# Perceiver, second cross attention: scores of two heads issued together late in the period, maximum moved behind the turns

**Profiler page.** How to read it: one execution, slowest core, us unless ns; L and a number is a source line. 1 busy time by engine, 2 the same in 40 slices (tenths; PEclk the granted TensorE clock), 3 DMA queues, 4 the chain that set the end, 5 groups by cost and what they waited for, 6 DMA issues and landing times.

```text
span 1699.4 us, 43250 instructions
## 1 busy us (share of the span) xinstructions
PE 1482.4 (87%) x17177; PEld 960.3 (57%) x17177; DVE 1186.7 (70%) x2629; ACT 1052.9 (62%) x2118; POOL 790.7 (47%) x749
## 2 busy tenths in 40 slices
PE   4898898889888966885999999999999999984799
PEld 2565565556655644773455555555555555554698
DVE  3687888888888875525677777777777777774433
ACT  1687787778787872431666666666666666661365
POOL 2687777777777870000444444444444444450000
PEclk9999999999999996898999999999999999996799
DMA  7678878887888776531989999899899898973496
GB/s 202 125 164 171 156 161 175 158 162 164 173 165 164 149 124 220 207 115 23 174 163 163 156 151 173 158 162 163 151 162 164 162 166 156 151 120 110 146 329 223
DMA packets 736508, 275.35 MB, mean 162 GB/s; under 512 B 667994, under 2 KB 725812, under 8 KB 736052
## 3 DMA queue, kind: packets, MB, share of 16 engines
q1 hardware_dynamic: 736308, 272.59, 78.1%
HBM read 92.57 MB, written 12.98 MB: 62 GB/s over the span
## 4 chain that ended last, share of the span: by engine, by line
PE 53%; DVE 15%; ACT 11%; issue 10%; DMA 8%; POOL 2%; SPq 0%; DVEq 0%; POOLq 0%; ACTq 0%
PE ps_ring L1444 13%; PE ps_o L1521 10%; DMA probsT<-expert_w 6%; PE ps_s L1484 5%; PE ps_o L1650 5%; DVE probsT L955 4%; PE ps_s L1492 3%; PE ps_s L1622 3%; DVE vals L955 3%; ACT vals L783 2%; PE ps_s L1401 2%; PE ps_ring L1395 2%; PE ps_o L1444 2%; ACT kT L810 2%; DVE O L1023 2%
## 5 line engine op out<-in xcount | busy, mean ns | idle before, releaser
L1444 PE MATMUL ps_ring<-w,ctxT 128*128 128x512 f16 (+1 forms) x1848 | 363.5, 333 | 22.3 <-DVE kT L969 8.1
L982 DVE CUSTOM_DVE_ANT_0 masked_s<-ps_s,pad,neg 128x896 f32<-128x896 f32 x224 | 256.8, 1147 | 77.4 <-issue 55.0
L1444 PEld LDWEIGHTS ps_ring<-w,ctxT 128*128 128x128 f16 x1848 | 160.9, 98 | 177.8 <-issue 26.7
L718 POOL CAST expert_w<-probs 128x896 f16<-128x896 f32 x112 | 104.3, 931 | 305.7 <-ACT probs L810 305.7
L783 ACT ACTIVATE vals<-ps_ring 128x256 f16<-128x256 f32 (+1 forms) x254 | 121.1, 477 | 196.8 <-PE ps_ring L1444 163.8
L810 ACT ACTIVATE probs<-masked_s,neg 128x896 f32<-128x896 f32 x224 | 233.8, 1044 | 5.0 <-DVE neg L982 4.5
L720 POOL TENSOR_TENSOR expert_w<-probs,expert_w 128x896 f16<-128x896 f32 x112 | 211.8, 1891 | 9.0
L955 DVE SCALAR_TENSOR_TENSOR vals<-ps_ring,vals 128x256 f16<-128x256 f32 (+1 forms) x254 | 137.4, 541 | 93.1 <-ACT vals L783 92.2
L1521 PE MATMUL ps_o<-probsT,vals 128*32 128x128 f16 (+1 forms) x6328 | 163.4, 226 | 40.4 <-DMA probsT<-expert_w 30.3
L1521 PEld LDWEIGHTS ps_o<-probsT,vals 128*32 128x32 f16 (+1 forms) x6328 | 141.6, 106 | 73.3 <-issue 67.7
L955 DVE SCALAR_TENSOR_TENSOR probsT<-ps_ring,probsT 128x384 f16<-128x384 f32 (+1 forms) x224 | 135.8, 617 | 11.2 <-ACT probsT L783 10.5
(11 more groups left out here) (360 smaller groups left out, 2833.1 us busy)
## 6 DMA issues: line engine op xcount, KB each, us to landing
expert_w<-in_L_ffn_W_dram SPq DMA_DIRECT2D x32, 1024.0 KB, 6.3
third<-in_ctx_dram SPq DMA_DIRECT2D x14, 896.0 KB, 6.9
kept_ctxT<-ctxT SPq DMA_DIRECT2D x14, 896.0 KB, 8.5
expert_w<-in_L_ffn_W_in_dram SPq DMA_DIRECT2D x8, 1024.0 KB, 6.8
expert_w<-in_L_ffn_W_out_dram SPq DMA_DIRECT2D x8, 1024.0 KB, 6.0
ctxT<-kept_ctxT SPq DMA_DIRECT2D x14, 512.0 KB, 5.2
ctxT<-kept_ctxT SPq DMA_DIRECT2D x14, 384.0 KB, 4.2
probsT<-expert_w SPq DMA_TRANSPOSE x168, 4.2
```

Source lines behind the costliest of these rows:

```text
L718: pool.tensor_copy(hi, whole(L, h)).then_inc(L.lead, 1)
L982: dve.tensor_tensor_reduce(masked_s[:, n, :], ps_s[:, 1024 * n:1024 * n + BLK], added, 1.0 if L.masked else -1.0, neg[:, (m + 2) % 3, h:h ...
L1444: ins = pe.matmul(dst, ctxT[:, x, c, t * P:(t + 1) * P], w16[:, c, y, half * w:(half + 1) * w], start=i == 0, stop=i == len(passes) - 1 an ...
```

**Timings so far.**

- time before, median of 3: 1703.25 us (1698.12 to 1705.79)
- the profiled execution: 1701.17 us, span 1699.4 us
- busy share of the span: PE 87%, DVE 70%, ACT 62%, POOL 47%

**Task.**

```python
x = x + _L1_xattn_ref(_layernorm(x, axis=-1), ctx_1024, Wq, Wkv, Wm, Wo, ...)
# inside it, for each of 16 heads of width 64
q = split_heads(x @ Wq)                    # 128 queries
k, v = split(ctx @ Wkv)                    # 12,544 keys, and 128 more of x itself
weights = softmax(q @ k.T * scale)         # over all keys
out = (weights @ v) merged over the heads, @ Wo + bo
```

**Change tried.** In the second cross attention alone, TensorE no longer makes the scores of head h at the start of period h. At the end of every even period, behind the projection and the turns, it makes the scores of heads h and h+1 together: first the products over the full 128 rows of both heads, then those over 64 rows of both. VectorE's maximum of head h moves from the start of period h to behind the trailing halves of that period; the factor multiplication (`rescale`) is ahead of it too, and the addition to the outputs stays behind it. The first cross attention is as before.

```diff
# VectorE
-                if h < HEADS:
+                if h < HEADS and L is L0:
                     maximum(L, b, m, h, kind)
                 for g in groups:
...
                     if g[0] == "natural":
                         half, t, following = L.natural_at(h)
                         natural(L, L.slot(m, half + 2 * following), half, t, L.at(b, g), L.high_at(b, g))
+                if h < HEADS and L is L1:
+                    maximum(L, b, m, h, kind)
                 if h % 8 == L.added_at and last_half:
# TensorE
+            def scores_of_two(b, first, kind):
+
+                if first % 8 == 0:
+                    pe.wait_ge(L1.keys_in[first // 8], 16 * 4 * (b + 1))
+                two = (first, first + 1)
+                keys = lambda h, rows_of, t0, t1: kT_half[h // 8][rows_of, t0:t1, h % 8, :]
+                for h in two:
+                    if h >= 2 or kind != "first":
+                        pe.wait_ge(L1.negmax, b * HEADS + (h - 1))
+                    for t0, t1 in RANGES:
+                        pe.matmul(ps_s[:, 1024 * (h % 2) + t0 * P:1024 * (h % 2) + t1 * P], q16[:, h, 0, :],
+                                  keys(h, slice(0, P), t0, t1), start=True, stop=False)
+                for h in two:
                     for r in (1, 0):
                         t0, t1 = RANGES[r]
                         rows_of = slice(64 * r, 64 * r + 64)
...
+                        ins = pe.matmul(ps_s[:, 1024 * (h % 2) + t0 * P:1024 * (h % 2) + t1 * P], q16[rows_of, h, 1, :],
+                                        keys(h, rows_of, t0, t1), start=False, stop=True)
+                    ins.then_inc(L1.scores, 1)
...
-                if h < HEADS:
-                    scores(L, b, h, kind)
+                if h < HEADS and L is L0:
+                    scores(b, h, kind)
...
+                if h < HEADS and L is L1 and h % 2 == 0:
+                    scores_of_two(b, h, kind)
                 if group is not None:
                     weighted(L, b, m, h, group)
```

More of the change, by code:

```diff
@@ L1464, in turn_keys, with scores @@
                 filled(L, at, ins)
-            def scores(L, b, h, kind):
+            def scores(b, h, kind):
                 n = h % 2
[L1468 to L1472, removed]
+                x = h // L0.heads_per_turn
+                if h % 2 == 0:
                     if h >= 4:
-                        out_of_ring(L, [L.at(b, ("keys", x))])
+                        out_of_ring(L0, [L0.at(b, ("keys", x))])
@@ L1475, in scores @@
                     elif kind == "first":
-                        out_of_ring(L, [L.at_first(("keys", x))])
+                        out_of_ring(L0, [L0.at_first(("keys", x))])
                     else:
-                        out_of_ring(L, [L.at(b - 1, ("keys", x))])
+                        out_of_ring(L0, [L0.at(b - 1, ("keys", x))])
                 if h >= 2 or kind != "first":
-                    pe.wait_ge(L.negmax, b * HEADS + (h - 1))
-                dst = ps_s[:, 1024 * n:1024 * n + BLK]
+                    pe.wait_ge(L0.negmax, b * HEADS + (h - 1))
@@ L1483, in scores @@
                 for t0, t1 in RANGES:
[L1484 to L1487, removed]
+                    ins = pe.matmul(ps_s[:, 1024 * n + t0 * P:1024 * n + t1 * P], q16[:, h, 0, :],
+                                    kT[:, x % 4, t0 * P:t1 * P], start=True, stop=True)
@@ new lines, in scores @@
+                ins.then_inc(L0.scores, 1)
+            def scores_of_two(b, first, kind):
[10 more added lines that the diff above has]
+                for h in two:
@@ L1491, in scores @@
                         rows_of = slice(64 * r, 64 * r + 64)
-                        ins = pe.matmul(dst[:, t0 * P:t1 * P], q16[rows_of, h, 1, :],
-                                        kT_half[h // 8][rows_of, t0:t1, h % 8, :], start=False, stop=True)
-                ins.then_inc(L.scores, 1)
+                        ins = pe.matmul(ps_s[:, 1024 * (h % 2) + t0 * P:1024 * (h % 2) + t1 * P], q16[rows_of, h, 1, :],
+                                        keys(h, rows_of, t0, t1), start=False, stop=True)
+                    ins.then_inc(L1.scores, 1)
             def weighted(L, b, m, h, g):
```

**Estimate beforehand.** The prediction took TensorE to bound the second cross attention before and a serial loop per head after. The loop's 208 us on top of 1703 gave 1911 us, with TensorE's saving hidden; range 1865 to 1970 us.

**Outcome.**

| | before | after |
|---|---|---|
| time, median | 1703.73 us (1698.12 to 1705.79) | 1894.87 us (1884.53 to 1899.06) |
| profiled execution, span | 1699.4 us | 1891.2 us |
| first to last maximum of the second cross attention | 709.3 us | 899.5 us |
| one block of 16 heads, steady state | 51.93 us | 65.24 us (of 12 blocks ten took 65.2, two 66.5) |

What follows compares the result with a forecast made beforehand.

Steps and rivals of the forecast that it cites:

- TensorE set the pace: Second cross attention before the change: TensorE bounds it, 224 heads in 708 us, 3.16 us a head or 50.6 a block.
- serial loop: Second cross attention, each head: maximum, exponentials, leading copy, trailing copies and next maximum run in series; 208 us more over 14 blocks.
- The links of the loop: Maximum to exponentials 1.19 us, exponentials 1.04, leading to trailing copy 0.63, trailing copies 1.68 for three, 0.62 for one.
- four periods with an extra operation: Four periods of each block, with a factor product or output addition, add an estimated 0.65 us each: 62.9 becomes 65.5 us.
- the sum: Second cross attention: plain and turn periods plus four extra operations make 65.5 us a block, 916 us over 14 blocks.
- TensorE's work to fit into the loop's time: Second cross attention: TensorE's 50.6 us of work a block fit into the loop's 65.5 us.
- 14 full blocks of 65.5 us: Second cross attention after the change: 14 blocks at 65.5 us make 916 us, 208 more than before.
- TensorE's saving: Paired scores in the second cross attention: halving a 0.14 us excess saves an estimated 16 us, hidden behind the loop.
- The clock: TensorE's clock might fall as it idles, making the time higher than 1911 us; the range leans upward to 1970 us.

**Why the prediction was right in its mechanism and 16 us too high.**

**What bound the kernel before, and what binds it now.** I held that TensorE set the pace of the second cross attention before, at 3.16 us a head, and that the late maximum would close a serial loop in each period (one head's share of a block): VectorE's maximum of the scores, ScalarE's exponentials, its leading copy of what TensorE put in a PSUM bank, VectorE's trailing copies of the same banks, the next maximum. That is so. In the second cross attention TensorE was busy 680 of 709.5 us before and 694 of 888 after, and VectorE and ScalarE now wait for each other in nearly every period (172 and 171 waits in 10.7 blocks of 16). The main cause of the 191 us is the order on ScalarE: the exponentials of head h-1 stand ahead of the copies of period h, so a maximum that stands behind those copies' trailing halves makes the next period's copies wait for it. With the same late scores and late maximum, and the exponentials moved behind the leading copies, the kernel took 1713.4 us instead of 1894.9. With the maximum alone moved, and the scores as before, it took 1929.7 us.

**The links of the loop.** Sized from rows of the kernel before: a plain period 3.48 us, one with turns 4.54, one with turns and no projection 3.92. Measured: 3.46, 4.52 and 3.92. The lengths of a loop's links could be read here from a trace in which the loop was not yet closed.

**The step that was wrong: four periods with an extra operation.** I counted 0.65 us for each factor multiplication and for each addition to the outputs on VectorE, four in a block. The factor multiplication is in the loop and cost 0.59 us (4.52 to 5.11). The addition stands behind the maximum and runs while ScalarE takes the exponentials; it cost 0.07 us, not 0.65, so the sum had about 16 us too much in 28 additions. Putting it ahead of the maximum made the kernel 26 us slower, 18 of them in its own two periods.

**What the sum left out.** I took TensorE's work to fit into the loop's time everywhere. It does not behind the factor products, where TensorE turns the factors that correct the outputs to a new maximum, twice in a block. There TensorE has waited 2.66 us for one of the ring of PSUM banks that VectorE's trailing copies free, and in 15 of 26 cases its clock then fell to the lower level for a few microseconds, so that it ended the next projection late and the period took about 4.8 us instead of 3.46. In the other 11, after the same wait, the clock stayed up and the period took 3.46. That is 1.3 us each, some 20 us in all, and it hid the term above: the steady block came out at 65.24 us where I had 65.5. That closeness is luck, as two errors of opposite sign cancelled.

**The step that made the 16 us.** I took 14 full blocks of 65.5 us, 916 us (the product is 917), and set them against a measured 708 us, in which the last block was shorter. From first to last maximum the stage takes 899.5 us after, as the last block holds fewer projections: its 15 intervals are 49.7 us. Like with like, a steady block grew by 13.3 us, not by the 14.9 that I compared, and from maximum to maximum the stage by 190 us instead of 208.

**TensorE's saving.** I held it to be an estimated 16 us and hidden. It is hidden. Its size is 0.23 us a pair, 26 us, as two heads take 1.39 us against 0.81 for one. I had it too small because I took the rate of the projection from the length of its group, 1.47 us, while the 0.81 us went from start to start. From start to start the six products took 1.30 us before:

```profile
1119.34 1.47 PE L1444 MATMUL ps_ring<-w,ctxT 128*128 128x512 f16 x6
1120.64 0.60 PE L1395 MATMUL ps_ring<-ident,kT 128*128 128x128 f32 x4
```

By that rate the 1408 columns take 0.60 us and half of the excess is 0.11 us a head, 24 us in all. Weight loading stands idle 0.37 us ahead of a 64-row product that follows one over all 128 rows, 224 times before and 112 times after. The Trainium skill, "TensorE: Matmul & The Clock Gate", section "Part 3: Packing small matmuls", says that weights load under running products only where the row groups differ. The 0.37 us fit that, the projection does not: its six products, all over the same 128 rows, follow each other every 0.22 us with a weight load of 0.1 us for each, so the loads ran under the products there. With the loop opened by moving the exponentials TensorE was busy 23 us less than before, yet the kernel was still 11 us slower: TensorE waited longer for the output addition and for the exponentials, by an estimated 1.8 us a block, as much as the pairs saved.

**The clock.** I leaned the range upward in case the clock fell as TensorE idles. It fell a little: 1.00 to 0.97 over the stage. In stretches of 2 us the fall shows behind these 15 factor products and otherwise only in the first block and the last. The reading that full speed comes only while TensorE is nearly always busy does not hold: 15 us with TensorE busy 79% of the time had a granted clock of 1.00.

**What was not forecast.** The late pair has a price of its own. With the maximum back at the start of its period and only the scores late, the kernel took 1797.1 us, 95 us above before: the maximum waits up to 3.0 us for its scores, and TensorE then 1.6 us for the ring bank that the trailing copy behind that maximum frees. The two prices, 95 us and (with the maximum alone) 227 us, do not add up to 191: once the loop sets the pace, late scores still come in time, and pairing them takes 35 us off. The traces show where. Behind a factor product the single scores stand ahead of the late projection, the clock fell each time, and that period takes 5.49 us in both halves of a block. The paired scores stand behind the projection, the clock fell in 15 of 26 cases, and the period takes 4.78 us in those and 3.46 in the rest.

**What to carry to other kernels.**

Before moving an operation within one engine's list, write down what the other engines' lists put ahead of the work that it will now stand behind. If engine A's operation of step h feeds an engine B operation that opens step h+1, and B's later work of step h+1 feeds A's work ahead of its operation, the steps run in series, and a step costs the sum of the links however idle the engines are. Either keep the feeding operation first in its step, or place the consumer last on the other engine: here the order of two calls on ScalarE was worth 181 us. Operations in such a loop cost their full length ahead of the feeding one and almost nothing behind it.

**What the runs showed of the hardware that was not expected.**

After a wait of 2.66 us for a ring bank and four short products, TensorE slowed in some cases and not in others. The kernel after, TensorE's timeline, and the granted clock of the stretch (the column behind POOL):

```profile
1148.61 0.63 PE L1586 MATMUL ps_o<-ident,factors 128*128 128x128 f32 x4 [2.66 <-DVE third L955]
1149.16 2.15 PE L1531 MATMUL ps_o<-probsT,vals 128*64 128x128 f16 x42
1151.24 2.29 PE L1446 MATMUL ps_ring<-w,ctxT 128*128 128x512 f16 x6
...
1181.89 0.63 PE L1586 MATMUL ps_ring<-ident,factors 128*128 128x128 f32 x4 [2.66 <-DVE vals L955]
1182.44 1.36 PE L1531 MATMUL ps_o<-probsT,vals 128*64 128x128 f16 x42
1183.74 1.47 PE L1446 MATMUL ps_ring<-w,ctxT 128*128 128x512 f16 x6
```

```profile
1149.00:1153.50 4.50, 4.50 (x52) 2.80 (x50) 2.20 (x6) 1.13 (x2) 1.32 (x1) 0.62 1.13 210
1181.50:1186.00 4.50, 4.11 (x58) 2.62 (x60) 2.98 (x7) 1.87 (x5) 2.02 (x2) 1.00 1.05 198
1119.00:1134.00 15.00, 11.89 (x135) 6.47 (x134) 8.79 (x21) 7.72 (x15) 3.18 (x4) 1.00 0.49 93
```

In the first case the 42 products of probabilities and values take 2.15 us instead of 1.36, the six projection products 2.29 instead of 1.47, at a granted clock of 0.62 over 4.5 us, so mostly at the lower level of 1.2 GHz. In the second, after the same wait, the clock was 1.00 and the products took their usual time. Over the first 26 of the 28 factor products, the kernel after waited 2.66 us each time and slowed 15 times; the kernel before waited 0.74 us and never slowed there; with only the maximum moved the wait was 2.88 us and all 26 slowed. What tells the 15 from the 11 no run shows. Nor is one long wait the only thing ahead of a fall: with only the maximum moved the clock fell at a second place of the half blocks too, behind waits of 0.50 and 1.50 us with two groups of score products between them, while with only the scores late a wait of 1.65 us was followed by full speed. Idle time in short gaps did not lower it: fifteen microseconds with 3.1 us of idle time spread over them had a granted clock of 1.00. The Trainium skill, "TensorE: Matmul & The Clock Gate", section "What's actually happening", has the clock gate pass either half or all of 2.4 GHz; the trace agrees: stretches of 2 us inside the slow places had 0.50 and most others 1.00, and the means between are mixtures. With only the maximum moved the stage ran at 0.90 on average and its slow periods took 5.49 us, so waits that a loop brings can cost a second time on TensorE, where the next engine waits for its work.
